# Two-layer graph network, second message round: one-hot matrices and message masks over two halves of a bin instead of four quarters

### What is the reference?

```python
# round B of layer 1; w = relu(edge_attr @ w1 + b1) @ w2 + b2, 320 numbers for each edge
wa = w[:, :NS * NS].reshape(E, NS, NS)
wb = w[:, NS * NS:].reshape(E, NV, NS)
s = s0[dst]                       # 16 channels, from round A
v = v0[dst]                       # 4 x 3 channels, from round A
path_a = jnp.einsum('ei,eij->ej', s, wa)
path_b = jnp.einsum('eic,ec,eij->ej', v, sh1, wb) * float(1.0 / np.sqrt(3.0))
msg = (path_a + path_b) * float(1.0 / np.sqrt(NS + NV))
node1 = _seg_mean(msg, src, N)    # mean of the messages of the edges with the same src
return _bn_scalar(node1, bn1_gs, bn1_bs)
```

### What does the change do?

One-hot matrices become 256 columns wide, and the mask tells two halves of a bin (2 x 256) instead of four blocks.

- In the preparation, POS becomes the place in a half of 256 (1 to 256): SLOT is worked out first from a scratch column, then a scratch column holds -256 where the block is 2 or 3, and POS is SLOT plus that. That is two instructions more in each of the 16 pieces (`STEPS` 32 becomes 34).
- `blocks` compares with two values (0 and 256) and gives two numbers for each edge; `masked`, `rest0` and `rest1` go over 8 x 2 x 16 = 256 numbers instead of 512.
- `squares` and `hot_nodes` go over 256 columns for each tile instead of 128.
- `nodes` makes two products for each tile, one for each 128 of the 256 columns of `bhot`, with 96 columns (2 halves x 3 parts x 16 channels) in place of 192. They are written to PSUM in two runs of 48 columns, so that `join` and `add` find the same layout as before.

```diff
         v = carve([GPT * TPG * ROW, GPT * TPG * 32, 2 * 2 * WN, EPG, 2 * EPG // 2, 2 * TPG * NS,
-                   2 * TPG * P // 2, TPG * P // 2, TPG * NV * SH, 8 * NS, 2 * TPG * 4, 2 * TPG * 4 * 3 * NS, 4, TPG])
+                   2 * TPG * P, TPG * P, TPG * NV * SH, 8 * NS, 2 * TPG * 2, 2 * TPG * 2 * 3 * NS, 2, TPG])
...
                     for h in range(2):
-                        for t in range(4):
-                            last = pe.matmul(pair[:, s % 2, h * 12 * NS:(h + 1) * 12 * NS], bhot[:, s % 2, 4 * h + t, :],
-                                             bupper[:, s % 2, 4 * h + t].rearrange("p m q c -> p (m q c)"), start=t == 0, stop=t == 3)
+                        sums_of = pair[:, s % 2, h * 12 * NS:(h + 1) * 12 * NS].rearrange("p (m b w) -> p m b w", m=2, b=2)
+                        for b in range(2):
+                            for t in range(4):
+                                last = pe.matmul(sums_of[:, :, b, :], bhot[:, s % 2, 4 * h + t, b * P:(b + 1) * P],
+                                                 bupper[:, s % 2, 4 * h + t].rearrange("p m q c -> p m (q c)"), start=t == 0, stop=t == 3)
...
-                        last = act.activation(bsq[:, t, :], ids512[:, 0:P], ACT.Square, scale=-1.0, bias=brow[:, s, t, POS_AT:POS_AT + 1])
+                        last = act.activation(bsq[:, t, :], ids512[:, 0:2 * P], ACT.Square, scale=-1.0, bias=brow[:, s, t, POS_AT:POS_AT + 1])
...
-                pl(ts(own[:, :, :, POS_AT], g3(t1p, TPG), 1.0, None, ALU.add))
-                pl(stt(out=own[:, :, :, SLOT_AT], in0=g3(t2p, TPG), scalar=float(P), in1=own[:, :, :, POS_AT], op0=ALU.mult, op1=ALU.add))
+                pl(ts(t1p, t1p, 1.0, None, ALU.add))
+                pl(stt(out=own[:, :, :, SLOT_AT], in0=g3(t2p, TPG), scalar=float(P), in1=g3(t1p, TPG), op0=ALU.mult, op1=ALU.add))
+                pl(ts(t2p, t2p, 2.0, -2.0 * P, ALU.is_ge, ALU.mult))
+                pl(tt(own[:, :, :, POS_AT], own[:, :, :, SLOT_AT], g3(t2p, TPG), ALU.add))
...
-                    tt(bblk[:, s % 2], blk.unsqueeze(2).broadcast_to([P, TPG, 4]),
-                       four.unsqueeze(1).broadcast_to([P, TPG, 4]), ALU.is_equal).then_inc(R.blocks, 1)
+                    tt(bblk[:, s % 2], blk.unsqueeze(2).broadcast_to([P, TPG, 2]),
+                       two.unsqueeze(1).broadcast_to([P, TPG, 2]), ALU.is_equal).then_inc(R.blocks, 1)
...
-                    tt(bpart[:, s % 2, :, :, 0, :], bmsg[:, s % 2].unsqueeze(2).broadcast_to([P, TPG, 4, NS]),
-                       bblk[:, s % 2].unsqueeze(3).broadcast_to([P, TPG, 4, NS]), ALU.mult).then_inc(R.masked, 1)
+                    tt(bpart[:, s % 2, :, :, 0, :], bmsg[:, s % 2].unsqueeze(2).broadcast_to([P, TPG, 2, NS]),
+                       bblk[:, s % 2].unsqueeze(3).broadcast_to([P, TPG, 2, NS]), ALU.mult).then_inc(R.masked, 1)
```

More of the change, by code:

```diff
@@ L358, in build @@
         bblk = v[10].rearrange("p (s t m) -> p s t m", s=2, t=TPG)
-        bpart = v[11].rearrange("p (s t m q c) -> p s t m q c", s=2, t=TPG, m=4, q=3)
-        bupper = v[11].bitcast(BF16).rearrange("p (s t m q c w) -> p s t m q c w", s=2, t=TPG, m=4, q=3, w=2)[:, :, :, :, :, :, 1]
-        four, blk = v[12], v[13]
+        bpart = v[11].rearrange("p (s t m q c) -> p s t m q c", s=2, t=TPG, m=2, q=3)
+        bupper = v[11].bitcast(BF16).rearrange("p (s t m q c w) -> p s t m q c w", s=2, t=TPG, m=2, q=3, w=2)[:, :, :, :, :, :, 1]
+        two, blk = v[12], v[13]
         vtmp = v[8].rearrange("p (t j c) -> p t j c", j=NV, c=SH)
@@ L1499, in _ @@
             dve.memset(vmax[:, :], 2.0).then_inc(psem, 1)
-            STEPS = 32
+            STEPS = 34
             g3 = lambda v_, c_: v_.rearrange("p (g t) -> p g t", t=c_)
@@ L1944, in back @@
                 link(dve.memset(into, 0.0))
-                link(ts(four, bins98[:, 0:4], float(P), None, ALU.mult))
+                link(ts(two, bins98[:, 0:2], 2.0 * P, None, ALU.mult))
                 dve.sem_inc(stage_set_up, 1)
```

### What does the profiler show before the change?

The page is one execution under the profiler, slowest core; times in us unless marked ns, Lnnn a source line. Parts: engine busy times, 40 slices in busy tenths (PEclk is TensorE's granted clock), DMA queues, the critical chain, the costliest instruction groups (busy, mean ns, idle before and its releaser), DMA issues. The chain is left out here.

```text
span 22008.2 us, 431318 instructions
## 1 busy us (share of the span) xinstructions
PE 14649.8 (67%) x100949; PEld 8462.0 (38%) x100949; DVE 18535.4 (84%) x34632; ACT 11892.1 (54%) x25942; POOL 15844.2 (72%) x17363
## 2 busy tenths in 40 slices
PE   6556777767777777777666656666666666666665
PEld 2553333334344344343566523333333333333332
DVE  8338888889899899899888888888888888888888
ACT  1004444448888888888899734444444444444443
POOL 0766777777777777777777667777777777777776
PEclk6767888788888888888666678878888888888787
DMA  5223233223333333333222222222222222222222
GB/s 171 68 72 112 102 105 104 102 103 104 105 102 103 105 100 105 101 104 105 44 32 32 28 45 39 39 39 39 39 39 39 39 39 39 39 39 39 39 39 36
DMA packets 1980248, 1527.91 MB, mean 69 GB/s; under 512 B 1365171, under 2 KB 1761203, under 8 KB 1924053
## 3 DMA queue, kind: packets, MB, share of 16 engines
q1 hardware_dynamic: 1496774, 1074.38, 17.3%
q0 software_dynamic: 461632, 418.91, 9.7%
q10 hardware_dynamic: 21456, 31.22, 0.4%
HBM read 1174.25 MB, written 348.96 MB: 69 GB/s over the span
## 5 line engine op out<-in xcount | busy, mean ns | idle before, releaser
L701 POOL DMA_INDIRECT arena<-s_tab,arena x6848 | 7071.4, 1033 | 2233.3 <-issue 1892.1
L794 POOL DMA_INDIRECT rows_d<-arena x6656 | 6517.7, 979 | 2481.9 <-issue 1918.4
L1051 PE MATMUL wide<-w,arena 64*128 64x320 f32 x13312 | 2862.0, 538 | 1727.2 <-DVE arena L1782 1716.0
L1151 PE MATMUL wide<-w,arena 64*128 64x320 f32 x13696 | 3345.1, 599 | 966.1 <-DVE arena L1963 959.6
L1416 ACT ACTIVATE arena<-duo,b 128x512 f32<-128x512 f32 x856 | 588.1, 687 | 5274.4 <-PE duo L1142 5274.4
L1963 DVE TENSOR_TENSOR arena<-wide,arena 128x640 f32<-128x640 f32 x3424 | 2809.4, 821 | 149.9 <-DVE arena L1955 121.5
L1791 DVE TENSOR_REDUCE arena<-arena 128x40 f32<-128x640 f32 x3328 | 2691.2, 809 | 222.9 <-DMA rows_d<-arena 221.9
L1972 DVE TENSOR_REDUCE arena<-arena 128x32 f32<-128x640 f32 x3424 | 2769.2, 809 | 0.0
L1782 DVE TENSOR_TENSOR arena<-wide,arena 128x640 f32<-128x640 f32 x3328 | 2700.5, 819 | 63.1 <-PE wide L1051 27.0
L1162 PE MATMUL pair<-arena 128*128 128x192 bf16 x6848 | 1021.1, 311 | 2274.4 <-DVE arena L1996 1083.0
L1051 PEld LDWEIGHTS wide<-w,arena 64*128 64x128 f32 x13312 | 1231.2, 212 | 2906.9 <-DVE arena L1782 2620.7
(11 more groups left out here) (257 smaller groups left out, 26883.9 us busy)
## 6 DMA issues: line engine op xcount, KB each, us to landing
arena<-rows_d SPq DMA_DIRECT2D x1712, 148.0 KB
arena<-in_attr SPq DMA_DIRECT2D x208, 1024.0 KB
T<-rel SPq DMA_DIRECT2D x208, 1024.0 KB
arena<-in_attr_rows SPq DMA_DIRECT2D x208, 768.0 KB
arena<-s_tab,arena POOLq DMA_INDIRECT x6848
rows_d<-arena POOLq DMA_INDIRECT x6656
arena<-rows_d SPq DMA_DIRECT2D x1200, 52.0 KB, 2.3
T<-rows_d SPq DMA_DIRECT2D x512, 52.0 KB
```

Of the source, the lines that this page charges most:

```text
L701: pool.indirect_dma_start(out=dst_, out_offset=None, in_=tab, in_offset=bass.IndirectOffsetOnAxis(ap=idx, axis=0)).then_inc(signal, 16)
L794: pool.indirect_dma_start(out=rows_d, out_offset=bass.IndirectOffsetOnAxis(ap=ui[:, s % GPT, t:t + 1], axis=0), in_=M[:, s % GPT, t, :], i ...
L1051: last = pe.matmul(wide[k % 2][:, j, 0:WN], hT[half, s % 2, k * P:(k + 1) * P], w2_sb[0][half, :], start=True, stop=True)
L1151: last = pe.matmul(wide[k % 2][:, j, 0:WN], bhT[half, s % 2, k * P:(k + 1) * P], w2_sb[1][half, :], start=True, stop=True)
```

### How long did it take before?

| | us |
|---|---|
| median of 3 runs | 22007.79 (22000.34 to 22013.42) |
| the profiled execution's own time | 22010.09 |
| its span from the first to the last instruction | 22008.2 |
| round B, from the first to the last gather and sum | about 12742 to 21924 of the span |
| first gather of round B | starts at 12741.9 |
| TensorE's granted clock, mean of the span | 0.789 of full speed |

### What was predicted before the run?

GpSimd's gathers were taken to set round B's pace, with VectorE following. From the profiled 22010.1 us, 514 saved in round B and 17 added in preparation gave 21513, less 2.3 for the runs' median: 21511 us, range 21385 to 21785.

### Did it help?

New time over old: 0.9775, so faster.

| | before | changed |
|---|---|---|
| median of the runs, us | 22008.96 (4 runs, 22000.34 to 22013.42) | 21506.04 (4 runs, 21500.73 to 21516.48) |
| ratio | | 0.9775, 95% interval 0.9761 to 0.9788 |
| span of the profiled execution, us | 22008.2 | 21498.7 |
| first gather of round B starts at, us | 12741.9 | 12783.2 |
| last gather of round B starts at, us | 21899.0 | 21390.0 |

The forecast was 21511 us. The agreement is closer than the working deserves: two terms were off by some 20 to 40 us and cancelled. Round B takes 8606.8 us from the first to the last gather, against 9157.1: 550 saved, where 514 were forecast. And it begins 41 us later, where 17 were forecast.

What follows compares the result with a forecast made beforehand.

Steps and rivals of the forecast that it cites:

- The three steps: Round B, VectorE's masked, rest0 and rest1: 0.42 us each instead of 0.68; rest1 clears its gather, rest0 still costs none.
- The mask's delay, 0.14 us: Round B: mean time the shortened mask still holds a gather in each group, 0.14 us where it was 0.39.
- the undisturbed 9.96 us: Round B: period of a group with no gather held, 8 x (0.94 + 0.305) us.
- period 10.10: Round B: new time for a group, 9.96 + 0.14 us, 0.60 less than before; 514 us saved over 856 groups.
- ScalarE at no cost: Round B: doubled squares and one-hot bring ScalarE to at most 8.1 us in a group, under 9.96, so 0.
- TensorE at no cost: Round B, `nodes`: sixteen products of 96 columns take 0.8 to 1.3 us, no change; upper bound 1.44 us more.
- rival 1: Round B: late TensorE products make rest1 slip, a gather is held by up to 0.30 us; 21768 us, 18%.
- The preparation, 17 us: Preparation on VectorE: new steps add 1.04 us to each of 16 pieces, 17 us in all (11 to 19).
- The one with all three steps on starts: Round B: masked, rest0 and rest1 all fall on gather starts, 0.30 us each; 22162 us; 7% including other losses.
- the delays are not VectorE's: Round B: VectorE's steps do not lengthen the gathers, GpSimd keeps its 10.70 us period; 22025 us, 5%.
- The rival of one delay that comes back: Round B: a two-input VectorE instruction again falls on a gather, period 10.40 us; 257 us saved, 21768 us, 18%.
- The rival without any delay: Round B: no gather is held any more, 633 us saved; 21392 us, 10%.

Runs made afterwards that it cites:

- e7: Changed kernel with seven of the eight gathers of a group, the eighth tile's rows left out: 20438.5 us.
- e3: Kernel before with mask, rest0 and rest1 over two of the four blocks only, the other messages left out: 21487.6 us beside 22018.4.
- e2: Changed kernel with VectorE's mask, rest0 and rest1 kept at 512 numbers: 22011.4 us.
- e4: Kernel before with rest0 alone over two of the four blocks: 21791.2 us.
- e5: Kernel before with rest1 moved ahead of reduce 1 instead of behind it, no work changed: 21561.1 us beside 22019.1.
- e8: Changed kernel with two exchanges on VectorE, mask behind multiply 1 and rest1 ahead of reduce 1: 21563.4 us, ratio 0.9792 to the kernel before.
- e6: Kernel before with rest1 as a one-input instruction (copy times 1, subtraction left out), same place, 512 numbers: 21652.5 us.
- e9: Kernel before with one more wait on SyncE in round B, so the row loads are issued later: 21876.1 us beside 22019.6.
- e10: Kernel before with twelve tiny memsets on VectorE behind the preparation: 22054.8 us beside 22019.6.

### Why was the prediction right?

**The bound.** GpSimd, not VectorE, though VectorE is the busier by the page. Right: VectorE's idle time ahead of the gathers stayed at 1.18 us, just under the 1.2 to 1.6 foretold, and e7 shows the next bound only at 8.8 us.

**The three steps.** 0.42 us each was forecast, 0.414 to 0.416 measured. rest1 clear of its gather: right, 0 held. rest0 still 0.25 behind a start in the timeline: right.

**The mask's delay, 0.14 us, was mis-sized**: it is 0.04. Two things took it down. The step worked from two groups, whose mean delay before the change was 0.39 us; over 45 groups it is 0.36. e3, whose landing is still 2.63, holds 0.09 at the mask. And the step took the landing as given (2.55 and 2.73 us in the two groups), while it is 2.44 (median) in the changed kernel, since the row loads leave later. Against this, the undisturbed 9.96 us was 0.03 too low (a gather takes 0.944, not 0.94 us), and the short adds and the turn of the vectors hold 0.02, which had no term. The "period 10.10" thus measured 10.06, and 514 us became 550.

**ScalarE at no cost**: right on time, wrong on effect. "SyncE's load behind `hot` is for four groups on" looked at who needs the load, not at what the load runs into: in e2, with the wide one-hots and the old steps, round B is 56 us shorter.

**TensorE at no cost**: right, 1.12 us in a group for sixteen. In rival 1, weights 2 at 16011.95 are said to start at the lower clock; the granted clock from 16011.4 to 16012.8 us is 1.00 of full speed. The offsets are read rightly, and nothing but that rival's words hangs on it.

**The preparation, 17 us**: 18.7 measured. The sum with a strided read took 917 ns (919 was taken), SLOT 894 where I took 760: the strided write is what costs, near the upper bound. The lower bound, 11 us, was not the lowest that the rows allow: with 0.592 for both strided steps it would have been 9. The rows of VectorE in the changed kernel, 40 to 539 us, answer to the earlier trace rows:

```profile
L1540 DVE TENSOR_TENSOR T<-T,arena 128x416 f32<-128x416 f32 x16 | 14.7, 917 | 0.6
...
L1538 DVE SCALAR_TENSOR_TENSOR T<-arena 128x416 f32<-128x416 f32 x16 | 14.3, 894 | 0.5
...
L1539 DVE TENSOR_SCALAR arena<-arena 128x416 f32<-128x416 f32 x16 | 6.0, 377 | 0.5
L1537 DVE TENSOR_SCALAR arena<-arena 128x416 f32<-128x416 f32 x16 | 6.0, 376 | 0.5
```

**Round A** was put at nothing, because only round B and the preparation are touched, and it got 24 us longer. Nothing in the profile of before could have priced it. That this and the mask's term largely cancel in the total is luck.

**The rivals.** The one with all three steps on starts did not come about; that the delays are not VectorE's was refuted by e4 and e5. The rival of one delay that comes back was real in e8, by a move of 0.7 us. The rival without any delay was nearer than its 10%: 0.04 of the 0.14 us is left.

### What carries over to other kernels?

Where an engine that issues indirect DMAs sets the pace, divide its period by the number of DMAs and look at those that run longer than the rest: what another engine runs at their start is what they cost. Then the place of an instruction is worth as much as its length, and an exchange of two may bring what a rewrite brings; but count margins over the spread of the landings, not from one group. A change on an engine with time to spare can still move when a transfer leaves, and so when another lands.

### What did the runs show of the hardware?

- A gather of 128 rows takes GpSimd 0.944 us and 0.305 us of gap. An instruction of VectorE that started 0.08 us or more before it and still runs 0.12 us after its start holds it: the gather then ends 0.82 us after that instruction (of 7464 gathers under one that ran on for 0.2 us or more, all were long). One that starts inside the gather costs it nothing (0.3% of 12476 were long). Where it started less than 0.08 us ahead, half of 1433 were long. This held for TENSOR_TENSOR with two SBUF inputs and for the TENSOR_SCALAR of e6, not for products that read PSUM and SBUF, nor for TENSOR_REDUCE (0.940 to 0.947 us with either running at the start).
- A gather landed after 2.63 us when the first of two row loads of 148 KB left 0.6 to 0.9 us behind its start, and after 2.41 us when it left 0.9 to 1.3 us behind it (changed kernel). With the load 4.41 us behind, it was 2.42 (e9).
- Twelve more instructions in VectorE's program ahead of a loop came with 33 us more in the loop's stage out of 8846 (e10; 34 against e9 on the same chip), 0.4%.
